# The last quad's four products in another order, and its output unit by unit

### What is the reference?

```python
    def _L0_conv_ref(x, w1, b1, g1, be1, w2, b2, g2, be2, w3, b3, g3, be3, residual_scale):
        ...
        out = jax.nn.relu(_bn(_conv(x, w1, b1, 1, 0), g1, be1))
        out = jax.nn.relu(_bn(_conv(out, w2, b2, 1, 1), g2, be2))
        out = _bn(_conv(out, w3, b3, 1, 0), g3, be3)
        out = jax.nn.softplus(residual_scale)[0] * out
        out = x + out
        return jax.nn.relu(out)

    def _L1_conv_ref(x, w1, w2, w3, bias1b, bias2a, bias2b, bias3a, bias3b, rscale, rbias):
        ...
        out = _conv(x, w1, 'VALID') + bias1b[0]
        out = _conv(out + bias2a[0], w2, 'SAME') + bias2b[0]
        out = _conv(out + bias3a[0], w3, 'VALID') + bias3b[0]
        return jax.nn.relu(out * rscale[0] + rbias[0] + x)
    ...
    x = _L0_conv_ref(...)
    x = _L1_conv_ref(x, ...)
    return x
```

### What does the change do?

Only the end of the program changes: the last quad (7), the output tiles of quad 6 and the stores from quad 5 on.

- **TensorE.** The last quad's products run in the order 2, 3, 0, 1. `conv_d(6, 0)` stands between products 3 and 0, `conv_d(6, 1)` to `conv_d(6, 3)` between 0 and 1. The last quad's output follows in eight one-unit tiles (`conv_d_unit`, three matmuls each), the four of the odd unit first.
- **t2 of the last quad.** ACT copies half of product 2 into both units (`evacuate_last`), DVE adds product 3, and products 0 and 1 are added when they come, each to the one unit that needs it (`t2_unit`). High and low parts are made a unit at a time (`high_unit`, `low_unit`).
- **Banks.** Quad 6's tiles use only SZ and SX in turn, and quad 7's the pairs SW, SZ, SX, SY.
- **Stores.** Quad 5 is stored in two units, quad 6 by tiles as before, quad 7 in five pieces: odd tiles 0-1, odd 2-3, even 0-1, even 2, even 3.

```diff
         def slot_d(q, c):
-            return {Q - 4: (SZ, SX, SZ, SX), Q - 3: (SZ, SY, SZ, SX), Q - 2: (SZ, SX, SY, SW), Q - 1: (SZ, SX, SY, SW)}.get(q, (SZ,) * CT)[c]
+            return {Q - 4: (SZ, SX, SZ, SX), Q - 3: (SZ, SY, SZ, SX), Q - 2: (SZ, SX, SZ, SX), Q - 1: (SW, SZ, SX, SY)}.get(q, (SZ,) * CT)[c]
...
-            for q in range(Q - 2):
+            for q in range(Q - 3):
                 sync.wait_ge(y_ready, 2 * q + 2)
                 sync.dma_start(out[:, 2 * q:2 * q + 2, :, :], x[:, 2 * q:2 * q + 2, :, :]).then_inc(out_stored, 16)
-            for c in range(2 * CT - 1):
-                q = Q - 2 + c // CT
-                sync.wait_ge(y_ready, 2 * (Q - 2) + c + 1)
-                sync.dma_start(out[:, 2 * q:2 * q + 2, c % CT, :], x_quad(q, c % CT)).then_inc(out_stored, 16)
-            for k in range(2):
-                sync.wait_ge(y_ready, 2 * (Q - 2) + 2 * CT + k)
-                sync.dma_start(out[:, U - 2 + k, CT - 1, :], x[:, U - 2 + k, CT - 1, :]).then_inc(out_stored, 16)
-            sync.wait_ge(out_stored, 16 * (Q - 2 + 2 * CT + 1))
+            for u in (U - 6, U - 5):
+                sync.wait_ge(y_ready, u + 1)
+                sync.dma_start(out[:, u, :, :], x[:, u, :, :]).then_inc(out_stored, 16)
+            for c in range(CT):
+                sync.wait_ge(y_ready, U - 4 + c + 1)
+                sync.dma_start(out[:, U - 4:U - 2, c, :], x_quad(Q - 2, c)).then_inc(out_stored, 16)
+            finished = U - 4 + CT
+            for u, tiles in ((U - 1, (0, 2)), (U - 1, (2, 4)), (U - 2, (0, 2)), (U - 2, (2, 3)), (U - 2, (3, 4))):
+                finished += tiles[1] - tiles[0]
+                sync.wait_ge(y_ready, finished)
+                sync.dma_start(out[:, u, tiles[0]:tiles[1], :], x[:, u, tiles[0]:tiles[1], :]).then_inc(out_stored, 16)
+            sync.wait_ge(out_stored, 16 * (Q - 3 + 2 + CT + 5))
...
+            def evacuate_last():
+                act.wait_ge(m_done, 4 * (Q - 1) + 1)
+                act.wait_ge(t2l_ready, Q - 1)
+                for k in range(2):
+                    last = nc.scalar.activation(t2f[:, k * N:k * N + N], ps[:, SW, 0:N], ACT.Copy, scale=0.5)
+                last.then_inc(ta_ready, 1)
+
+            def high_unit(i, k):
+                act.wait_ge(unit_ready, i + 1)
+                if i == 0:
+                    act.wait_ge(d_done, CT * (Q - 2))
+                part = slice(k * N, k * N + N)
+                nc.scalar.activation(halves_t2(Q - 1)[0][:, part], t2f[:, part], ACT.Identity, bias=bias_t2[:, 0:1]).then_inc(unith_ready, 1)
...
-            evacuate_m(Q - 1)
+            evacuate_last()
             finish(Q - 3, 1)
-            high_t2(Q - 1)
-            for c in range(CT):
+            finish_tile(Q - 2, 0)
+            high_unit(0, 1)
+            for c in range(1, CT):
                 finish_tile(Q - 2, c)
-            for c in range(CT - 1):
-                finish_tile(Q - 1, c)
-            for k in range(2):
-                finish_half(k)
+            high_unit(1, 0)
+            finish_unit(0, 1)
+            finish_unit(1, 0)
...
+            def t2_unit(i, k):
+
+                dve.wait_ge(m_done, 4 * (Q - 1) + 3 + i)
+                dve.wait_ge(t2_ready, Q)
+                part = slice(k * N, k * N + N)
+                nc.vector.scalar_tensor_tensor(t2f[:, part], ps[:, slot_m(Q - 1, 1 - k), 0:N], -1.0 if k else 1.0, t2f[:, part],
+                                               ALU.mult, ALU.add).then_inc(unit_ready, 1)
+
+            def low_unit(i, k):
+                dve.wait_ge(unith_ready, i + 1)
+                high, low = halves_t2(Q - 1)
+                part = slice(k * N, k * N + N)
+                nc.vector.scalar_tensor_tensor(low[:, part], t2f[:, part], bias_t2[:, 0:1], high[:, part].bitcast(F32),
+                                               ALU.add, ALU.subtract).then_inc(unitl_ready, 1)
+
+            def sum2_unit(i, k, c):
+                dve.wait_ge(d_done, CT * (Q - 1 + i) + c + 1)
+                tile = x[:, U - 2 + k, c, :]
+                nc.vector.scalar_tensor_tensor(tile, ps[:, slot_d(Q - 1, c) + k, 0:N], scal[:, RSCALE:RSCALE + 1], tile,
                                                ALU.mult, ALU.add).then_inc(sum_ready, 1)
...
+                    pe.wait_ge(sum_ready, CT * q - 1 + c)
                 high, low = halves_t2(q)
...
+            def conv_d_unit(i, k, c):
+
+                if c == 0:
+                    pe.wait_ge(unith_ready, i + 1)
+                    pe.wait_ge(unitl_ready, i + 1)
+                if i == 0:
+                    pe.wait_ge(*((t2_ready, Q), (sum_ready, CT * (Q - 2) + 3), (sum_ready, CT * (Q - 2) + 4), (unit_ready, 2))[c])
+                part = slice(k * N, k * N + N)
+                high, low = halves_t2(Q - 1)
+                three(slot_d(Q - 1, c) + k, wd, c, high[:, part], low[:, part], True, True).then_inc(d_done, 1)
...
-            for k in range(4):
-                conv_m(Q - 1, k)
-            for c in range(CT):
+            conv_m(Q - 1, 2)
+            conv_m(Q - 1, 3)
+            conv_d(Q - 2, 0)
+            conv_m(Q - 1, 0)
+            for c in range(1, CT):
                 conv_d(Q - 2, c)
-            for c in range(CT):
-                conv_d(Q - 1, c)
+            conv_m(Q - 1, 1)
+            for i, k in enumerate((1, 0)):
+                for c in range(CT):
+                    conv_d_unit(i, k, c)
```

More of the change, by code:

```diff
@@ L196, in build @@
             sem(n) for n in ("t2_ready", "t2h_ready", "t2l_ready", "d_done", "sum_ready", "y_ready"))
+        unit_ready, unith_ready, unitl_ready = (sem(n) for n in ("unit_ready", "unith_ready", "unitl_ready"))
         block = ctx.enter_context(nc.Block())
@@ L607, in finish_tile, with finish_unit @@
                 nc.scalar.activation(x_quad(q, c), x_quad(q, c), ACT.Relu, bias=bias_y[:, 0:1]).then_inc(y_ready, 1)
[L609 to L612, removed]
+            def evacuate_last():
[10 more added lines that the diff above has]
+                nc.scalar.activation(halves_t2(Q - 1)[0][:, part], t2f[:, part], ACT.Identity, bias=bias_t2[:, 0:1]).then_inc(unith_ready, 1)
+            def finish_unit(i, k):
+                for c in range(CT):
+                    act.wait_ge(sum_ready, CT * (Q - 1 + i) + c + 1)
+                    tile = x[:, U - 2 + k, c, :]
+                    nc.scalar.activation(tile, tile, ACT.Relu, bias=bias_y[:, 0:1]).then_inc(y_ready, 1)
             for c in range(CT):
@@ L946, in t2_last @@
             def t2_last(q):
-                dve.wait_ge(m_done, 4 * q + 4)
-                dve.wait_ge(tb_ready, q + 1)
+                dve.wait_ge(m_done, 4 * q + (2 if q == Q - 1 else 4))
+                dve.wait_ge(*((ta_ready, Q) if q == Q - 1 else (tb_ready, q + 1)))
                 nc.vector.scalar_tensor_tensor(t2f[:, 0:N], ps[:, SW + 1, 0:N], 0.5, t2f[:, 0:N], ALU.mult, ALU.add)
@@ L1042, in _ @@
             low_t2(Q - 2)
-            t2_sum(Q - 1)
             t2_last(Q - 1)
             sum2(Q - 2, 0)
-            low_t2(Q - 1)
-            for c in range(1, CT):
[L1048 to L1052, removed]
+            t2_unit(0, 1)
+            sum2(Q - 2, 1)
+            low_unit(0, 1)
+            sum2(Q - 2, 2)
+            sum2(Q - 2, 3)
+            t2_unit(1, 0)
+            sum2_unit(0, 1, 0)
+            low_unit(1, 0)
+            for c in range(1, CT):
+                sum2_unit(0, 1, c)
+            for c in range(CT):
+                sum2_unit(1, 0, c)
         @block.tensor
@@ L1293, in conv_d @@
                         pe.wait_ge(sum_ready, CT * q - 1 if c == 0 else CT * q + 1)
[L1294 to L1300, removed]
                 else:
-                    pe.wait_ge(sum_ready, CT * (q - 1) + c + 1)
+                    pe.wait_ge(sum_ready, CT * q - 1 + c)
                 high, low = halves_t2(q)
[L1304 to L1308, removed]
-                    tile(slot_d(q, c), wd, c, high, low, True, True, (t2l_ready, q + 1)).then_inc(d_done, 1)
+                tile(slot_d(q, c), wd, c, high, low, True, True, (t2l_ready, q + 1)).then_inc(d_done, 1)
+            def conv_d_unit(i, k, c):
[7 more added lines that the diff above has]
+                three(slot_d(Q - 1, c) + k, wd, c, high[:, part], low[:, part], True, True).then_inc(d_done, 1)
             for c in range(CT):
```

1 line of the change is left out of this document (added).

### Where does the old version spend its time?

How to read it: one execution, slowest core, us unless ns; L and a number is a source line. 1 busy time by engine, 2 the same in 40 slices (tenths; PEclk the granted TensorE clock), 3 DMA queues, 4 the chain that set the end, 5 groups by cost and what they waited for, 6 DMA issues and landing times.

```text
span 281.8 us, 3922 instructions
## 1 busy us (share of the span) xinstructions
PE 269.6 (96%) x1482; PEld 249.7 (89%) x1482; DVE 235.8 (84%) x373; ACT 195.9 (70%) x266; POOL 30.8 (11%) x32
## 2 busy tenths in 40 slices
PE   7999999999999988999999999999999999999990
PEld 3588886899999957968898999999999999999990
DVE  1497887999999568789899799797997997979592
ACT  3487763689868649659795855976958939383683
POOL 0000001000000029918000202002002000000000
PEclk9999999999999999999999999999999999999998
DMA  7999904000000010000000000040050040523187
GB/s 247 410 426 422 422 21 178 22 0 2 0 0 0 2 38 0 2 0 1 2 0 0 0 2 0 3 199 28 2 228 0 28 202 0 228 101 130 57 343 286
DMA packets 6818, 28.44 MB, mean 101 GB/s; under 512 B 912, under 2 KB 3472, under 8 KB 5904
## 3 DMA queue, kind: packets, MB, share of 16 engines
q1 hardware_dynamic: 6512, 27.79, 24.7%
q10 hardware_dynamic: 288, 0.40, 0.4%
HBM read 15.35 MB, written 12.85 MB: 100 GB/s over the span
## 4 chain that ended last, share of the span: by engine, by line
PE 84%; DVE 8%; ACT 4%; DMA 1%; issue 1%; ACTq 0%; SPq 0%; DVEq 0%
PE ps L1120 32%; PE ps L1106 20%; PE ps L1109 10%; PE ps L1087 8%; PE ps L1078 6%; PE ps L1191 4%; ACT x L607 2%; PE ps L1174 2%; PE ps L1168 2%; DMA x<-x_dram 1%; DVE vl L804 1%; DVE x L961 1%; DVE x L919 1%; ACT at L524 0%; PE ps L1220 0%
## 5 line engine op out<-in xcount | busy, mean ns | idle before, releaser
L562 ACT ACTIVATE x<-x,shift 128x784 f32<-128x784 f32 x32 | 30.1, 948 | 12.7 <-DVE x L919 12.4
L919 DVE SCALAR_TENSOR_TENSOR x<-ps,scale,x 128x784 f32<-128x784 f32 x32 | 32.6, 1029 | 1.0 <-PE ps L1109 0.8
L924 DVE TENSOR_TENSOR xl<-x,xh 128x784 fp32r<-128x784 f32 x28 | 26.8, 994 | 7.8 <-ACT xh L569 7.8
L1120 PE MATMUL ps<-vh,wu0h 128*128 128x364 f32 (+1 forms) x96 | 32.2, 336 | 0.9 <-ACT vh L468 0.7
L1120 PE MATMUL ps<-vh,wu0l 128*128 128x364 f32 (+1 forms) x96 | 32.0, 333 | 0.0
L1120 PE MATMUL ps<-vh,wu1l 128*128 128x364 f32 (+1 forms) x96 | 32.0, 333 | 0.0
L1120 PE MATMUL ps<-vh,wu1h 128*128 128x364 f32 (+1 forms) x96 | 31.9, 333 | 0.0
L961 DVE SCALAR_TENSOR_TENSOR x<-ps,scal,x 128x784 f32<-128x784 f32 x31 | 31.4, 1026 | 0.0
L1120 PE MATMUL ps<-vl,wu0h 128*128 128x364 f32 (+1 forms) x96 | 30.8, 334 | 0.0
L569 ACT ACTIVATE xh<-x 128x1568 fp32r<-128x1568 f32 x14 | 21.1, 1509 | 2.5 <-PE ps L1109 2.4
L1120 PE MATMUL ps<-vl,wu1h 128*128 128x364 f32 (+1 forms) x96 | 21.6, 333 | 0.0
(11 more groups left out here) (203 smaller groups left out, 700.6 us busy)
## 6 DMA issues: line engine op xcount, KB each, us to landing
x<-x_dram SPq DMA_DIRECT2D x15, 784.0 KB, 7.7
out_dram<-x SPq DMA_DIRECT2D x6, 1568.0 KB, 5.2
out_dram<-x SPq DMA_DIRECT2D x7, 392.0 KB, 3.7
raw<-w_dram SPq DMA_DIRECT2D x1, 1088.0 KB, 5.1
raw<-w_dram SPq DMA_DIRECT2D x1, 576.0 KB, 8.6
raw<-w_dram SPq DMA_DIRECT2D x2, 256.0 KB, 3.1
x<-x_dram ACTq DMA_DIRECT2D x2, 196.0 KB, 4.0
x<-x_dram SPq DMA_DIRECT2D x2, 196.0 KB, 4.1
```

Source lines behind the costliest of these rows:

```text
L562: nc.scalar.activation(x_quad(q, c), x_quad(q, c), ACT.Relu, bias=shift3[:, c:c + 1]).then_inc(x1_ready, 1)
L919: nc.vector.scalar_tensor_tensor(x_quad(q, c), ps[:, bank:bank + 2, 0:N], scale3[:, c:c + 1], x_quad(q, c), ALU.mult, ALU.add).then_inc(s_ ...
L924: nc.vector.tensor_tensor(pair(xl[:, c, :]), x_quad(q, c), pair(xh[:, c, :]).bitcast(F32), ALU.subtract).then_inc(xl_ready, 1)
L1120: return nc.tensor.matmul(by_row(ps[:, bank, 0:N])[:, :, a:RW - b], wu[part][:, TILE[k] + dw, :], by_row(v[:, k, :])[:, :, b:RW - a], star ...
```

### How fast was the old version?

| | us |
|---|---|
| median of 3 runs | 282.97 |
| lowest and highest | 282.18, 284.28 |
| the profiled execution's own time | 283.54 |
| its span | 281.8 |
| TensorE busy in the span | 269.6 (96%) |
| VectorE busy | 235.8 (84%) |
| ScalarE busy | 195.9 (70%) |

### Did it help?

New time over old: 0.9943, so faster.

| | before | changed |
|---|---|---|
| median, 9 runs each | 283.51 us | 281.24 us |
| lowest and highest | 282.18, 284.28 | 280.75, 282.78 |
| the profiled execution's span | 281.8 | 280.1 |

The ratio is 0.9943, with a 95% interval of 0.9922 to 0.9963: 1.6 us faster (1.0 to 2.2). Forecast were 1.2 us and 281.8. The gain is under the one per cent named as "no change", yet clear of the noise with nine runs of each.

A forecast was written before the change was run, and what follows sets the result against it. The store backlog, not compute, was taken as the bound: bytes through at 278.95 instead of 280.15 gain 1.2 us, receipt and last 0.45 stay, so median 282.97 - 1.2 = 281.8 us. Range 281.0 to 283.4.

The forecast's parts named there:

- the one per cent named as "no change": Whole kernel: 2.8 us, about what a measurement can tell from no change; chance of staying within it 0.95.
- The bound, stores and not compute: Kernel's end: the store backlog ends last, engines dry at 280.15, after the last ReLU at 277.36.
- quad 6's backlog: Stores from quad 6's tile 1 on: 2.81 MB behind 271.66, taking 7.55 us at 372 GB/s.
- TensorE's work and its wait: Tail on TensorE: 84 matmuls stay, conv_d(6,3) waits some 0.3, product 1 is complete at 271.2.
- Half-size prices: Last quad's unit steps: 0.52 on ACT, 0.58 on DVE, unit sums at 0.53 pitch; compute ends 0.05 later.
- The gain on the bytes, 1.2: Last stores: 1.6 MB issued from 273.95, flowing from 274.65, through at 278.95 instead of 280.15.
- The receipt (1.2 from the last data to landing) stays: Behind the last data: the 1.2 us until the last store lands was taken as unchanged.
- Slower stores (1): Last quad's smaller stores move slower, at 340 GB/s: gain only 0.3 to 0.7, 282.3 to 282.7; chance 0.13.
- TensorE waits (2): conv_d(6,2) and conv_d(6,3) wait for banks, delaying product 1: 0.1 to 0.7 slower, 283.1 to 283.7; chance 0.12.
- A fixed landing (3): Last store lands a fixed 3.8 behind the ReLU chain however short the queue: gain 0.1, 282.9; chance 0.08.
- A gain over 1.8 (4): Kernel's end: would need a last ReLU before 277, so faster sums; chance 0.05.

The follow-up runs named there:

- b1: The kernel before without the stores of quad 6's tiles 1 to 3 (1.2 MB never written); ratio to the kernel before 0.9949.
- b2: The changed kernel without the stores of quad 6's tiles 1 to 3 (1.2 MB never written); ratio to the kernel before 0.9948.
- e1: The changed kernel with its four products in a row (2, 3, 0, 1) and quad 6's four output tiles behind them; ratio to the kernel before 0.9963.
- a3: The kernel before, products and quad 6 in the old order, with the last quad's output and stores by units as in the change; ratio 1.0006.
- a1: The kernel before with only quad 5's store split into two units; ratio to the kernel before 0.9987.
- c1: The changed kernel with the last quad's one-unit tiles alternating odd and even, stored in the old shapes; ratio to the kernel before 1.0008.
- a4: The changed kernel with the last quad stored in eight single tiles instead of five pieces; ratio to the kernel before 0.9948.
- d1: The changed kernel with the last quad stored in six pieces, odd tile 0 alone first; ratio to the kernel before 0.9941.
- b3: The kernel before with quad 6's output and quad 7's tiles 0 and 1 stored as pairs of tiles of one unit; ratio 0.9996.
- a2: The changed kernel with quad 5 stored whole again; ratio to the kernel before 0.9972.

### Why was the prediction right, step by step?

- **The bound, stores and not compute: right. The part of quad 6's backlog in it: too large.** b1 and b2 show the bound by taking bytes away, e1 by ending compute 0.37 earlier for nothing. But without quad 6's three tiles the kernel before is dry only 0.5 earlier (b1), because the last quad's own 1.6 MB then set the end.
- **Where the 0.7 on the bytes come from.** From the kernel before (18.67) to the last quad in units (a3, 18.34) it is 0.33. From there to the products in the order 2, 3, 0, 1 with t2 by units (e1, 17.92), whose stores leave 0.45 earlier, it is 0.42. From there to the interleaving (17.94) it is nothing. These are the parts in this order of adding them. Quad 5 in units, which e1 has too, moves the dry point by nothing (a1). The prediction laid the whole gain on quad 6's tiles leaving early.
- **TensorE's work and its wait: right.** Product 1 was to be complete 271.2 - 261.53 = 9.67 behind the common point; DVE's step on it starts at 270.98 - 261.26 = 9.72. The wait before conv_d(6, 3) was put at 0.3, and TensorE lost 0.3.
- **Half-size prices: right to 0.1.** ACT's half L626 took 0.61 to 0.63 (taken: 0.52), DVE's half L997 0.63 (0.58), L1003's seven 3.82, which is 0.53 a piece as taken. Together that is about the 0.12 by which compute ended later than forecast (0.17 for 0.05).
- **The gain on the bytes, 1.2: mis-sized, 0.7 measured** (dry 18.67 to 17.94). The step that failed is the start of the last quad's first store, put at 273.95. Its own chain has the sum of odd tile 1 start at 272.97, end 0.62 later, and the ReLU another 0.6, so 274.2; measured are 274.09 in a trace that is 0.27 ahead, 274.36 on the clock of the first. That is 0.4 of the 0.5 missing, and the other 0.1 is the time from issue to first data, 0.8 for 0.7 taken. The rate was right: 1.6 MB from 274.9 to 279.15 is 378 GB/s.
- **"The receipt (1.2 from the last data to landing) stays": wrong, and worth 0.6 to 0.8.** It is 0.7 to 1.0 of lag of a single DMA engine plus 0.5. In the changed kernel the lag is 0.1 to 0.2. This term, which I took as constant, made up for the one before: 0.7 on the bytes and 0.6 to 0.8 on the lag are the 1.4 to 1.8 by which the tails differ, against 1.6 measured. About half of the gain is thus a term that the prediction put at nothing. That the time came out close is in that part luck.
- **Rivals.** Slower stores (1): the small ones move at 378 GB/s; out. TensorE waits (2): product 1 comes when it was to come, and behind it TensorE loses 0.1; out for this change, but c1 shows that the mechanism has its price, a wait of 1.5 on TensorE and 1.14 on the dry point. A fixed landing (3): 2.4 instead of 3.8; out. A gain over 1.8 (4) needed no earlier ReLU, only the lag gone as well; the interval still reaches 2.2.
- The Trainium skill's "VectorE: DVE Perf Modes" warned of the short instructions. The trace agrees that a cut costs: a half takes 0.53 of DVE's time against 0.47 for half of a full sum. Compute ends later for it, and no time was lost, since DVE was not what ended last. Its "DMA: Bandwidth & Descriptors" has under "Latency and other measured facts" that two of the DMA engines are usually slower than the others in traces, with a cause that it ties to DMAs issued from GpSimd and does not give for those from SP. The traces here show the work of one engine late, behind stores issued from SP; which one, they do not tell.

**What stays open.** What makes the one engine lag. It was 0.6 or more in both traces of the kernel before, in a3 and in a4, and at most 0.2 in the changed kernel, d1 and e1, with less to store (b1, b2), with longer rows (b3), and in c1 and a1. In the changed kernel it is there too, between 273.6 and 274.4 (0.08 and 26 GB/s above), and over before the last quad's data arrive: a gap longer than the lag seems to clear it. But a1 has the full backlog of short rows and a lag of 0.2 only, so the rule isn't complete. a1 differs from the kernel before only in quad 5's two unit stores, long done by then; why they take the lag away is not shown. Nor is a2's 0.8 us placed. Each variant has one trace, so only for the two main kernels do two traces speak against chance.
